# Layer 3: forward transforms interleaved, channel mixing in two banks per slot, square root and reciprocal in place, second inverse transform on four row groups

## The edit

The first transforms are no longer all made before the second ones: nine come before second transform 0, three before 1, two each before 2 and 3. The mean term is added in two halves (`centre`). `sums` moves from slots 0 and 1 to slots 3 and 4. Mixing moves from slots 2 to 10 to slots 5 to 9, with two selects and two mixes per slot. The root and the reciprocal are written in place in SS (now four buffers); SC has two, OWN three. The first inverse follows second transform 11. `inverse2` runs four times, once per slot from slot 12 on, each with eight matmuls of 32 rows by 256 columns on the four row groups, and each followed by four calls of `finish`.

```diff
+    UPTO = (9, 12, 14) + (NG,) * (NG - 3)
+    SUMS = 3
+    MIXES = 5
-    SLOTS = 11
+    ROUND = NG - 4
...
 # TensorE
-            def inverse2(i):
...
-                nc.tensor.matmul(P[:, FREE[i % 4], :], IV[:, i // 2, :], cblk[:, i % 2, :], start=True, stop=True).then_inc(inv2_done, 1)
+            def inverse2(r):
+
+                if r == 0:
...
                     gate(pe, inv1_ev, 2, passed)
+                else:
+                    gate(pe, turned, 4 * r, passed)
+                for j in (2 * r, 2 * r + 1):
+                    for n in range(4):
+                        part = slice(32 * n, 32 * n + 32)
+                        mm = nc.tensor.matmul(P[:, FREE[n // 2] + n % 2, 256 * (j % 2):256 * (j % 2) + 256], IV[part, j, :], cblk[part, :],
+                                              start=True, stop=True)
+                mm.then_inc(inv2_done, 1)
...
             for i in range(NG):
-                first(i)
+                while firsts < UPTO[i]:
+                    first(firsts)
...
                 second(i)
-                if i == 0:
+                if i == SUMS:
                     gate(pe, rows_ev, NG, passed)
+                    gate(pe, centred, 5, passed)
                     sums(0)
-                elif i == 1:
+                if i == SUMS + 1:
                     sums(1)
-                elif i >= 2:
-                    if i >= 3:
-                        select(i - 3)
-                    mix(i - 2)
...
+                if MIXES <= i <= MIXES + 4:
+                    for q in (2 * (i - MIXES), 2 * (i - MIXES) + 1):
+                        if q >= 2:
+                            select(q - 2)
+                        if q < NB:
+                            mix(q)
+                if i == MIXES + 5:
+                    select(NB - 1)
+                if i == MIXES + 6:
+                    inverse1()
+                if i >= ROUND:
+                    inverse2(i - ROUND)
...
 # ScalarE
             for i in range(NG):
+                while evicted < UPTO[i]:
+                    evict(evicted)
...
                 square(i)
                 if i >= 1:
                     root(i - 1)
-                if i == SLOTS + 1:
+                if i == MIXES + 7:
...
 # VectorE
+            def centre(h):
+
+                c = slice(C // 2 * h, C // 2 * h + C // 2)
+                dve.wait_ge(first_ev, NG * h + NG)
+                for t in (GY, SIN):
+                    v.tensor_tensor(t[:, c, 0], t[:, c, 0], MB[:, c], ALU.add).then_inc(centred, 1)
...
             for i in range(NG):
-                if i >= 1:
+                for j in range(UPTO[i - 1] if i else 9, UPTO[i]):
+                    rows(j)
...
+                if i >= 1 and i < NG - 1:
                     invert(i - 1)
...
-                if 2 <= i < 2 + NB:
-                    keep_own(i - 2)
-                if i == SLOTS:
+                if MIXES < i <= MIXES + 4:
+                    keep_own(2 * (i - MIXES - 1))
+                    keep_own(2 * (i - MIXES - 1) + 1)
+                if i == MIXES + 5:
+                    keep_own(NB - 1)
+                if i == MIXES + 6:
                     unfold()
...
+                if ROUND <= i < NG - 1:
+                    for j in range(4 * (i - ROUND), 4 * (i - ROUND) + 4):
                         finish(j)
+            invert(NG - 2)
+            finish(NG - 4)
             invert(NG - 1)
-            for j in range(3 * (NG - SLOTS - 2), NG):
+            for j in range(NG - 3, NG):
                 finish(j)
```

More of the change, by code:

```diff
@@ L1802, in layer3 @@
     NG = C // CG
-    NS = 3
-    NQ = 4
+    NSC = 2
+    NSS = 4
+    NO = 3
+    NQ = 8
     QC = C // NQ
     QG = NG // NQ
-    FREE = (6, 7, 0, 1)
+    FREE = (6, 0)
+    UPTO = (9, 12, 14) + (NG,) * (NG - 3)
+    SUMS = 3
+    MIXES = 5
     NB = 9
-    SLOTS = 11
+    ROUND = NG - 4
     XY, GY = R[:, 0:C, :], R[:, C:2 * C, :]
@@ L1822, in layer3 @@
         XM = sb("XM", [128, 2, HM + 1, NM, 2])
-        LATE = sb("LATE", [128, 3, CG * W])
+        OWN = sb("OWN", [128, NO, CG * W])
         EARLY = PRE[:, 0:6 * CG * W].rearrange("p (n w) -> p n w", n=6)
-        SC, SS, RT = EARLY[:, 0:NS], EARLY[:, NS:2 * NS], LATE
+        SC, SS = EARLY[:, 0:NSC], EARLY[:, NSC:NSC + NSS]
         first_half = T1[:, 0].rearrange("p f s c -> p (f s c)")
@@ L1831, in layer3 @@
         IV = first_half[:, 0:NG // 2 * W].rearrange("p (j y) -> p j y", j=NG // 2)
[L1832 to L1837, removed]
+        OF = second_half[0:NF, 0:C * NM].rearrange("p (c g) -> p c g", c=C)
+        cblk = sb("cblk", [128, 2 * W])
+        BROAD = sb("BROAD", [128, 256])
+        ones, spread_mean, MB = BROAD[0:C, 0:128], BROAD[0:C, 128:128 + C], BROAD[:, 192:192 + C]
         P = ctx.enter_context(nc.psum_tensor("f_P", [128, 8, 512], F32))
@@ L1886, in by_vector @@
         def by_vector(i):
-            return i in (13, 15)
+            return i in (14, 15)
         def pair_of_banks(i):
@@ L1921, in second @@
             def second(i):
-                if i == 0:
-                    gate(pe, first_ev, 2 * NG, passed)
-                    gate(pe, centred, 3, passed)
+                gate(pe, centred, 2 if i < NG // 2 else 4, passed)
                 if i >= 2:
@@ L1945, in mix @@
                     gate(pe, sums_ev, 8, passed)
-                if q == 2:
-                    gate(pe, first_ev, 2 * NG, passed)
                 if q >= 3:
@@ L1963, in select @@
                 gate(pe, own_ready, q + 1, passed)
-                nc.tensor.matmul(P[:, 1, 0:wide], SEL[:, q], OWN[:, q % 2, 0:wide], start=q == 0, stop=q == NB - 1,
+                nc.tensor.matmul(P[:, 1, 0:wide], SEL[:, q], OWN[:, q % NO, 0:wide], start=q == 0, stop=q == NB - 1,
                                  ).then_inc(selected, 1)
@@ L1973, in inverse1 @@
                         mm.then_inc(inv1_done, 1)
-            def inverse2(i):
-                if i == 0:
+            def inverse2(r):
+                if r == 0:
                     pe.wait_ge(const_loaded, 16)
-                gate(pe, inv1_ev, i // 8 + 1, passed)
-                if i == 1:
                     gate(pe, inv1_ev, 2, passed)
-                if i >= 4:
-                    gate(pe, turned, i - 3, passed)
-                nc.tensor.matmul(P[:, FREE[i % 4], :], IV[:, i // 2, :], cblk[:, i % 2, :], start=True, stop=True).then_inc(inv2_done, 1)
@@ L1985, in _ @@
-            for i in range(NG):
-                first(i)
[L1987 to L1996, removed]
@@ L1997, in _ @@
-            for i in range(SLOTS):
+                else:
[6 more added lines that the diff above has]
+                mm.then_inc(inv2_done, 1)
@@ new lines, in _ @@
+            firsts = 0
+            for i in range(NG):
+                while firsts < UPTO[i]:
+                    first(firsts)
+                    if firsts == 2:
+                        pe.wait_ge(sum_ready, 1)
+                        nc.tensor.matmul(P[:, 5, 0:1], gsum[:, :], st[:, 0:1], start=True, stop=True).then_inc(mean_ready, 1)
+                    if firsts == 4:
+                        pe.wait_ge(ones_ready, 1)
+                        pe.wait_ge(diagonal, 1)
+                        nc.tensor.matmul(P[:, 4, 0:C], ones, spread_mean, start=True, stop=True).then_inc(means_done, 1)
+                    if firsts == 5:
+                        pe.wait_ge(sq_ready, 1)
+                        nc.tensor.matmul(P[:, 5, 1:2], gsum[:, :], st[:, 2:3], start=True, stop=True).then_inc(var_ready, 1)
+                    firsts += 1
@@ L1998, in _ @@
                 second(i)
-                if i == 0:
+                if i == SUMS:
                     gate(pe, rows_ev, NG, passed)
+                    gate(pe, centred, 5, passed)
                     sums(0)
-                elif i == 1:
+                if i == SUMS + 1:
                     sums(1)
-                elif i >= 2:
-                    if i >= 3:
-                        select(i - 3)
-                    mix(i - 2)
-            second(SLOTS)
-            select(NB - 1)
-            second(SLOTS + 1)
@@ L2027, in square @@
                 act.wait_ge(second_done, i + 1)
[L2028 to L2033, removed]
+                if i >= NSC:
+                    act.wait_ge(square_sums, i - NSC + 1)
+                nc.scalar.activation(SC[:, i % NSC], P[:, 2 + i % 2, :], ACT.Square).then_inc(cos_sq, 1)
                 nc.scalar.activation(group(GY, i), P[:, 2 + i % 2, :], ACT.Identity, bias=tiny).then_inc(cos_read, 1)
-                nc.scalar.activation(SS[:, i % NS], P[:, 4 + i % 2, :], ACT.Square).then_inc(sin_sq, 1)
+                if i >= NSS:
+                    act.wait_ge(ratio_ready, i - NSS + 1)
+                nc.scalar.activation(SS[:, i % NSS], P[:, 4 + i % 2, :], ACT.Square).then_inc(sin_sq, 1)
             def root(i):
                 act.wait_ge(square_sums, i + 1)
-                if i >= NS:
-                    act.wait_ge(ratio_ready, i - NS + 1)
```

(80 more changed lines are left out.)

## What the kernel has to compute

```python
def _L3_conv_ref(x, weights1, weights2):
    def dht2(x):                       # cas = cos + sin, along both axes
        y = jnp.einsum('bimn,gn->bimg', x, cas_col)
        return jnp.einsum('mf,bimn->bifn', cas_row, y)
    def compl_mul2d(x1, x2):           # channel mixing, mode by mode
        x1n, x2n = _neg_freq(x1), _neg_freq(x2)
        e = lambda a, b: jnp.einsum('bixy,ioxy->boxy', a, b)
        return 0.5 * (e(x1, x2) - e(x1n, x2n) + e(x1, x2n) + e(x1n, x2))
    cos_part = dht2(x)
    sin_part = dht2(jnp.flip(x, axis=(-2, -1)))
    phase = jnp.arctan2(sin_part, cos_part)
    out_dht = zeros                    # only 2 x 16 x 16 modes are kept
    out_dht = out_dht.at[:, :, :16, :16].set(compl_mul2d(cos_part[:, :, :16, :16], weights1))
    out_dht = out_dht.at[:, :, -16:, :16].set(compl_mul2d(cos_part[:, :, -16:, :16], weights2))
    y = dht2(out_dht) / (128 * 128)
    return y * jnp.cos(phase)          # cos(phase) = cos_part / sqrt(cos_part^2 + sin_part^2)
# the layer: x = x + _L3_conv_ref(_gn(x), weights1, weights2)
```

## The kernel as it stood

| | before |
| --- | --- |
| median of 3 runs | 1006.56 us |
| the profiled execution's own time | 1004.89 us |
| its span, slowest core (7) | 1003.1 us |
| spans of the 8 cores | 984.6 to 1003.1 us |
| TensorE busy, whole span | 839.8 us (84%) |
| VectorE busy | 677.1 us (68%) |
| ScalarE busy | 350.7 us (35%) |
| GpSimd busy | 314.3 us (31%) |
| TensorE busy, 840 to 1003 us | 129.06 us of 163 |
| VectorE busy, 840 to 1003 us | 83.81 us of 163 |
| GpSimd busy, 840 to 1003 us | 58.00 us of 163 |

### One profiled run, no edit

One profiled execution on the slowest core, in us unless ns is written; L12 is line 12 of the kernel. 1 busy time (PEld: TensorE's weight loads), 2 busy tenths in 40 slices (PEclk: granted clock), 3 DMA queues, 4 the chain that ended last, 5 costly groups with the idle time before them and its releaser, 6 DMA issues. The chain is left out here.

```text
span 1003.1 us, 11823 instructions; the slowest of 8 cores (984.6 to 1003.1 us)
## 1 busy us (share of the span) xinstructions
PE 839.8 (84%) x4204; PEld 642.1 (64%) x4204; DVE 677.1 (68%) x963; ACT 350.7 (35%) x519; POOL 314.3 (31%) x197
## 2 busy tenths in 40 slices
PE   0467799899954999999999999696899978988793
PEld 0455599898942788887788788485344426874561
DVE  3789978968435858888998753412599961156664
ACT  3478848849007433122212112112211113423430
POOL 0000000000000000776878780120578850023456
PEclk9999999999967899999999999899699987757766
DMA  8000000000081100000000001130435722010005
GB/s 186 0 1 1 1 2 1 1 1 1 1 177 35 33 0 1 1 1 0 1 1 1 1 2 63 39 113 0 129 87 178 78 46 108 1 35 1 1 1 167
DMA packets 32842, 37.44 MB, mean 37 GB/s; under 512 B 10673, under 2 KB 28305, under 8 KB 31154
## 3 DMA queue, kind: packets, MB, share of 16 engines
q1 hardware_dynamic: 30866, 36.22, 14.6%
q10 hardware_dynamic: 1920, 0.48, 0.3%
HBM read 26.30 MB, written 4.19 MB: 30 GB/s over the span
## 5 line engine op out<-in xcount | busy, mean ns | idle before, releaser
L1060 POOL TENSOR_TENSOR lines<-lines,PRE 128x1024 f32<-128x1024 f32 x64 | 157.8, 2465 | 122.1 <-DVE PRE L1161 115.8
L221 DVE TENSOR_TENSOR a_D<-a_iota,a_COORD 128x1024 f32<-128x1024 f32 x96 | 117.4, 1225 | 17.9 <-PE a_P L389 17.9
L314 ACT ACTIVATE a_D<-a_D 128x1024 f32<-128x1024 f32 x96 | 105.3, 1097 | 49.9 <-DVE a_D L221 49.7
L389 PE MATMUL a_P<-a_D 128*128 128x128 f32 x768 | 99.6, 282 | 25.6 <-DVE a_D L539 22.8
L389 PEld LDWEIGHTS a_P<-a_D 128*128 128x128 f32 x768 | 91.9, 193 | 40.5 <-DVE a_D L539 34.2
L1054 POOL MEMSET lines<- 128x1152 f32 x2 | 2.1, 1057 | 321.2 <-POOLq L58 321.2
L1161 DVE SCALAR_TENSOR_TENSOR PRE<-b_P,b_b3m,b_Y 128x1024 f32<-128x1024 f32 x64 | 81.8, 1282 | 29.2 <-PE b_P L1038 27.5
L944 PE MATMUL b_P<-b_G,b_W0P 128*128 128x512 f32 x288 | 92.8, 409 | 6.1 <-ACT b_W0P L849 6.1
L1740 DVE TENSOR_TENSOR WP<-d_P,g_G 128x512 f32<-128x512 f32 x144 | 90.7, 684 | 4.5 <-PE d_P L1678 3.5
L1038 PE MATMUL b_P<-b_G,b_W3P 128*128 128x512 f32 x288 | 91.0, 397 | 0.5 <-DVE PRE L1161 0.5
L1004 PE MATMUL b_P<-b_G,b_WFP 128*128 128x512 f32 x288 | 91.2, 398 | 0.0
(11 more groups left out here) (304 smaller groups left out, 1317.2 us busy)
## 6 DMA issues: line engine op xcount, KB each, us to landing
WP<-in_w_pairs_dram SPq DMA_DIRECT2D x4, 2080.0 KB, 8.5
a_D<-in_x_dram SPq DMA_DIRECT2D x8, 512.0 KB, 13.2
lines<-in_x_dram SPq DMA_DIRECT2D x8, 512.0 KB, 14.3
lines<-lines SPq DMA_DIRECT2D x128, 32.0 KB, 4.0
out_dram<-lines SPq DMA_DIRECT2D x4, 1024.0 KB, 5.2
WP<-in_pairs_dram SPq DMA_DIRECT2D x8, 384.0 KB, 5.8
g_WT<-WP SPq DMA_DIRECT2D x24, 72.0 KB, 3.7
PRE<-in_pairs_dram SPq DMA_DIRECT2D x4, 384.0 KB, 4.5
```

The lines of the kernel that those rows point to most:

```text
L221: return nc.vector.tensor_tensor(D[:, g % UN], bc(iota[:, :].unsqueeze(1).unsqueeze(1), [128, 2, GR, 128]), bc(COORD[:, :, at:at + GR].uns ...
L314: nc.scalar.activation(flat(g), flat(g), ACT.Abs).then_inc(abs_ready, 1)
L389: mm = nc.tensor.matmul(P[:, ROWS[g % 4], 128 * r:128 * r + 128], D[:, g % UN, 0, r, :], D[:, g % UN, 1, r, :], start=True, stop=True)
L1060: nc.gpsimd.tensor_tensor(pair(T, p), pair(T, p), PROD[:, (p * ADDS + t - 1) % NS], ALU.add).then_inc(added, 1)
```

## A guess before measuring

While the mixes run, a loop bounds the kernel, not an engine: second transform, squares, root, reciprocal, keep_own, select. First inverse 24 us later, less 2 us on the tail, gives +22 us: 1028 us, range 1013 to 1040.

## On the chip

Slower: a run takes 2.8% more time than it did.

The kernel after takes 1034.91 us (median of 4 runs, 1034.07 to 1035.04) against 1007.57 us for the kernel before on the same chip: ratio 1.0276, 95% interval 1.0256 to 1.0297. It is 27 us slower. The profiled execution took 1035.04 us, with a span of 1033.2 us on its slowest core (6).

What follows compares the result with a forecast made beforehand.

Steps and rivals of the forecast that it cites:

- The mechanism that it named: In the mixing slots, select waits for keep_own behind a reciprocal released by the same second transform; nothing fills the gap.
- the later start of the first inverse: First inverse starts at about 977 us against 953.34 before, 24 us later, with 12 second transforms behind it instead of 13.
- the part behind it: From the first inverse to the end: counted as 2 us given back in the sum.
- The gap: Between the second transform's end and select: 6.4 us, 3.35 of them the reciprocal, with no other second transform inside.
- The slot: A mixing slot after the change: 2.4 + 6.4 + 2 x (1.3 + 1.5) = 14.4 us, two mixes but one second transform.
- the clock: TensorE clock, which may fall in the new idle gaps; given no size, only part of the range.
- The early part: First transforms, six second ones, both sums, mixes 0 and 1 end near 902 us; interleaving removes only small waits.
- The slots before it: Ahead of the first inverse: slots 6 to 8 take 43 us, slot 9 11.6, slot 10 9, slot 11 about 11.
- The step on the tail: Last slots: inverse2 falls from 20.1 us busy to about 5, but reciprocals, finish and GpSimd limit the gain to 1 to 4.
- The strongest way to the other side: Interleaving and shorter inverse2 remove 15 us of second inverse and some 10 of idle TensorE, gaps partly covered: 1000 us; faster 0.06.

## Review

### Why the prediction was right

The forecast was 1028 us, 22 us more than before, in a range of 1013 to 1040; it came out at 1034.91 us, 27 us more. The mechanism that it named was the one. Two terms of its sum missed to the same side: the later start of the first inverse, put at 24 us, was 27.5, and the part behind it, which was to give 2 us back, took 2.6 more. Together that is 30.1 us, the difference of the two profiled spans (1003.1 and 1033.2 us).

- Main cause. The change puts two mixes into each slot, and puts their mask products on VectorE behind a reciprocal that waits, over ScalarE, for the second transform just before the select that needs the mask. TensorE stands still for 6.4 to 6.5 us in four slots, 5.9 us in a fifth and 8.6 us ahead of the first inverse: 40.2 us of waits on the slowest core against 13.6 on the slowest core before, 26.6 more. Shown twice: with the mask products and the unfolding put ahead of the reciprocal, and nothing else moved, the kernel took 990.6 us, where the unchanged one took 1032.17 us on another chip (the kernel before was at 996.60 and 996.98 us beside them); and with the two mixes per slot alone, put into the kernel before, the time was 1.0364 times that of before.
- The gap was forecast at 6.4 us from the kernel before, whose chain has the same sequence, filled there by another second transform. It measured 6.4 to 6.5 in four slots: exact, since no TensorE time is in it.
- The slot was mis-sized. The prediction had 2.4 for the second transform, 6.4 for the gap and 2 x (1.3 + 1.5) for two selects and two mixes, 14.4 us in all; slots took 15.05, 15.70 and 14.96. The missing part is the clock of select: the first select behind a gap took 2.04 us instead of 1.3, at a granted clock of 0.50. Over these slots the granted clock was 0.67 to 0.68, against 0.76 to 0.78 over the mixing slots before. The prediction put the clock only into its range. (Its 1.5 us for a mix is more than the 1.19 of the row that it read, but the six mixes took 1.19 to 1.87 us, 1.5 in the mean.) With the gaps filled by useless matmuls and the waits for the mask as long, the granted clock was 0.90 to 0.97 instead of 0.56 to 0.78 and the kernel 7 to 9 us faster on the same chip, of a loss of 35 us there. The Trainium skill, in "TensorE: Matmul & The Clock Gate", Part 1 on the clock gate, says that the throttled state is the default and that activity releases it; these two runs agree with it.
- The early part was right. The first two mixes were to end near 902 us and ended at 900.62. Interleaving was said to remove only small waits; with all first transforms in front again the kernel took 1036.39 us against 1032.17 us, on two chips, so it gained some 4 us, which isn't clear of noise.
- The start of the first inverse was forecast at 977 us and came at 980.85. The slots before it were put too short by 45.7 - 43, 13.2 - 11.6, 9.2 - 9 and 12.2 - 11 us, 5.7 in all; the earlier start of the mixing slots gave 1.4 back.
- The step on the tail missed. A gain of 1 to 4 us was expected from there; from the start of the first inverse to the end of the span it was 1033.2 - 980.85 = 52.4 us, against 1003.1 - 953.34 = 49.8 before, 2.6 us more. With the two mixes per slot alone, which keeps the old tail, it was 1028.4 - 979.60 = 48.8. The four-row-group inverse did become cheap, 7.2 us busy instead of 20.1 (about 5 was forecast). But TensorE waited 3.4 us for it at 988.19 us, and the trace shows why: ScalarE copies the result of the first inverse behind the squares of a second transform that TensorE now makes only after that inverse, at 984.60 us, where before that second transform came first. The copies start at 990.38 us and the second inverse at 991.57. Another 4.3 us passed at 1001.28 us until products on VectorE, again behind a reciprocal, had freed the banks; VectorE and GpSimd were each busy for all of 1000 to 1010 us. No run takes these waits apart, and the kernel after also writes its output in eight stores instead of four. The Trainium skill, in "TensorEngine Tiling (Array Packing)", Theoretical Speedup, gives up to 4 times for a small dimension of 32. The busy time here fell 20.1 / 7.2 = 2.8 times, at clocks that were not equal. It bought no time.
- The strongest way to the other side was 1000 us: interleaving and the cheaper inverse take some 25 us out of the path, and the gaps are partly covered. That didn't happen in this order of work. With VectorE's order changed the gaps were covered, at 990.6 us.
- The size of the loss depends on the core and the chip, which the prediction left open, and there its total owes something to luck. In the profiled executions the slowest core before, core 7, went from 1003.1 to 1032.1 us, 29.0 more, but core 0 from 985.2 to 1022.5, 37.3 more. On core 0 the three waits grew by 40.2 - 16.3 = 23.9 us; its granted clock also fell from 0.98 (890 to 936 us) to 0.71 (895 to 975 us), while core 7 before was at 0.74 already. On the second chip the change cost 35 us (996.98 to 1032.17).

### What to carry to other kernels

When work is bunched, follow each consumer back through every engine's program order, not only through its data: a 0.6 us product behind a 3.35 us reciprocal became a wait of 6.4 us, because the reciprocal itself waited for the step just ahead of the consumer. The chain of waits of the old kernel already holds the length of that loop; what changes is how much other work lies inside it. Put short products that feed the bottleneck engine ahead of long ones that don't. A matmul that becomes nearly three times cheaper bought nothing here, where its start and what follows it wait for other engines. When a step moves to another place on one engine, look at what stands ahead of its follower on the next: TensorE waited 3.4 us for the copies of the first inverse that way.

### What the runs showed of the hardware

An idle gap on TensorE costs more than its length: the select of 128x512 behind a gap took 2.04 us at a granted clock of 0.50, which is the level of 1.2 GHz. It took 1.27 to 1.31 us at 0.81, and 1.05 to 1.10 us at 1.00. With useless matmuls in the gaps the first selects behind them took 1.10 to 1.72 us in one run and 1.10 to 2.05 us in another.

The gaps themselves don't follow that clock: all eight cores of the kernel after waited 25.1, 6.5 and 8.6 us, at mean granted clocks from 0.894 to 0.914. A reciprocal of 128x512 took 3.35 us on VectorE, a product of the same size 0.64 to 0.69.

Cores with the same work were granted different clocks. Kernel before, 841 to 861 us, in the first transforms with TensorE busy throughout, core 0 and then core 7 (stretch and its length in us, then busy us and count of TensorE's matmuls, its weight loads, VectorE, ScalarE and GpSimd, then granted clock, DMA share, GB/s):

```profile
841.00:861.00 20.00, 20.00 (x95) 17.35 (x94) 5.58 (x27) 12.03 (x23) 0.00 (x0) 1.00 0.00 0
```

```profile
841.00:861.00 20.00, 20.00 (x78) 16.71 (x77) 4.48 (x22) 9.87 (x19) 0.00 (x0) 0.81 0.00 0
```

Core 6 had 0.81 too, the other five 0.96 to 1.00, and cores 6 and 7 have the longest spans, 998.5 and 1003.1 us against 984.6 to 996.0. After the change seven of eight spans lie between 1029.2 and 1033.2 us in this execution; in another they lie between 1018.1 and 1032.3.
